# First turn of the windowed-attention stage: projections ahead of values, the rotation in pairs of groups; at the change of layers one exchange ahead of a weight load

## The chip, the core and the metric

The kernel runs on one core of one Trainium2 chip. The metric is the device time of one execution in microseconds (us). TensorE is called PE below, VectorE DVE, ScalarE ACT, GpSimd POOL and SyncE SP. SP issues all the transfers that matter here, from one queue in order.

## What is computed

The input is a sequence of 4096 tokens with 256 features. A normalised copy goes through three branches: a state-space convolution, a two-layer transformer with local attention, and, after a sum and another normalisation, a recurrence with exponential decay. The change is in the second, the transformer. One of its layers, cut to what matters:

```python
h = shift_token(x)                       # half of the features come from the token before
q, k, v = split(h @ wqkv)                # 8 heads of 64
q = l2norm(q) * qs; k = l2norm(k) * ksc
q = q * cos * scale + rotate_half(q) * sin * scale
k = k * cos / scale + rotate_half(k) * sin / scale
o = local_attention(q, k, v)             # windows of 128, each looks at itself and the one before
x = x + o @ wo
h = layernorm(shift_token(x)); h = h @ w1 + b1
a, g = split(h); x = x + (a * gelu(g)) @ w2 + b2
```

`rotate_half` swaps the two 32-row halves of each head (the sign is in the sine table). Here a feature is a partition, so that swap is a move between partitions, and the kernel does it by DMA.

## The kernel before

**Tiling and turns.** `stage_windows` works on chunks of 512 tokens. A turn `n` is one chunk in one layer: turns 0 to 7 are the first layer, 8 to 15 the second. A turn has an attention part (`attend`, 16 units of one window and one pair of heads) and a transform part (output product, layer norm, feed forward). The next turn's queries, keys and values are made inside the transform part of the turn before, woven in by hand. Turn 0 has no turn before it, so its queries, keys and values are made by straight code ahead of the loops: that is the first place the change touches.

**What a turn's queries and keys take.** Eight products `project(n, j)` of six 128x512 matmuls each (a float32 product by bf16 parts), in banks 2 + j % 4; j = 0, 1 are the queries of head pairs 0 and 1, j = 2, 3 the keys of these, j = 4 to 7 the same of pairs 2 and 3. Two j make a group g, four groups in all. ACT copies each product twice (`copies`: `raw` for the rotation, L1946, and its square into `raw2`, which is printed as end_loads, L1947). SP exchanges the halves of a group by four transfers (`exchange_halves`, L1351). DVE does, for each group, `with_cosines` (L1690), `with_sines` (L1696, waits for the exchange), `rotate` (L1702) and `scale_unit` (L1711 for queries, L1714 for keys), each on 128x1024. The norms come from PE `sum_squares` (L1438), ACT `norms` (L1953, L1956) and PE `spread_norms` (L1449), once per half of four products. The values are four more products of six matmuls (`values`, same lines L98 to L100), copied by ACT (L1930) into `V`. Only two groups' slots exist in `raw`, `halves_swapped` and `with_cos`, so group g + 2 has to wait for group g.

**The order before the loops.** Engines run their own instruction streams in program order and meet at semaphores. PE: values 0 to 3, then a wait for four constant loads, projections 0 to 3, sums of squares of half 0, projections 4 to 7, spread, sums and spread of half 1, and then a wait for all four groups (`unit_ready`) ahead of the first two score steps `first_scores(0, 0)` and `first_scores(0, 1)` (L1465). `project(n, j)` for j < 4 waits that V was copied out of its bank, for j >= 4 that projection j - 4 was. ACT: four copies of values, then the eight double copies, with `norms(0)` behind copy 4. DVE: shifted input, a wait for the constants, three small mask instructions (L1893 to L1896), the three that make `spread`, and then the groups one after another, each through all four steps. The first instruction of `attend` on DVE is `mask_and_top` (L1762, printed as masked<-banks), which stands behind the last `scale_unit` in DVE's stream.

**The change of layers.** Turn 7's transform part holds turn 8's queries and keys. SP's stream there: load of the next layer's qkv weights and of the first rope tables, then `sp.wait_ge(wo_done ...)` for turn 7's output product (turn 7 is the last that uses the old `wo`), the load of the new `wo` (512 KB), and then the four exchanges of turn 8. DVE's stream in `middle`: `with_cosines` of group 0, the first half of the output product's residual (L1809), `with_sines` of group 0, the second half of the residual, the sum (L1815) on which PE's mean (L1535) waits, the centring (L1817, L1819). In every other turn the exchange has no such wait ahead of it.

Of the kernel before, what the change touches and what calls it, by code (L numbers as in the profile page):

```python
# [1114 lines left out]
def stage_windows(nc, a, m, sem):  # L1115
# [16 lines left out]
    with ExitStack() as ctx:  # L1132
# [88 lines left out]
        EDGES, MASKS, COLUMNS, SPREAD = 5, 8, 10, 11  # L1221
# [54 lines left out]
        def now(eng, signal, turn, k=None):  # L1276
            eng.wait_ge(signal.sem, signal.at(turn, k))

# [35 lines left out]
        def _(sp):  # L1314
# [23 lines left out]
            def exchange_halves(turn):  # L1338

                for g in range(GROUPS):  # L1340
                    now(sp, raw_ready, turn, 2 * g + 2)
                    sp.sem_inc(sp_turn, 1)

                    if g >= 2:
                        now(sp, roped, turn, g - 1)
                    else:
                        earlier(sp, roped, turn, g + 3)
                    sp.sem_inc(sp_turn, 1)
                    for r in range(4):
                        to, source = slice(32 * r, 32 * r + 32), slice(32 * (r ^ 1), 32 * (r ^ 1) + 32)  # L1350
                        sp.dma_start(halves_swapped[to, slots(g), :], raw[source, slots(g), :]).then_inc(swapped[g % 2].sem, 16)  # L1351
# [8 lines left out]
            load_rope(0, 0)  # L1360
            load(mask_loaded[:, :], a["mask"], consts_in)
            load(starts[:, :, :], a["starts"], consts_in)
            load(pairs[:, :, :], a["pairs"], consts_in)
# [16 lines left out]
            load_rope(CHUNKS, 0)  # L1380
            sp.wait_ge(wo_done.sem, wo_done.at(CHUNKS - 1))
            load_parts(to_wo, to_w1, wo_in.sem)
            exchange_halves(CHUNKS)
# [19 lines left out]
        def _(pe):  # L1403
# [7 lines left out]
            def values(n, w):  # L1411

                if w == 0:
                    now(pe, shift_ready, n)
                for kt in range(KT):
                    last = product_of_parts(nc, ps[:, 2 + w, :], shifted_x(kt, w),
                                            lambda r: wqkv[:, r, kt, 2 * INNER:3 * INNER],
                                            start=(kt == 0), stop=(kt == KT - 1))
                last.then_inc(v_done.sem, 1)

            def project(n, j):

                if j < 4:
# [206 lines left out]
            for w in range(SUB):  # L1630
                values(0, w)
            pe.wait_ge(consts_in, 16 * N_CONSTS)
            for j in range(4):
                project(0, j)
            sum_squares(0, 0)
            for j in range(4, 2 * PAIRS):
                project(0, j)
            pe.wait_ge(made, SPREAD)
            spread_norms(0, 0)
            sum_squares(0, 1)  # L1640
            spread_norms(0, 1)
            now(pe, unit_ready, 0)
# [10 lines left out]
        def _(dve):  # L1653
# [63 lines left out]
            def queries_and_keys(n):  # L1717
                for g in range(GROUPS):
                    with_cosines(n, g)
                    with_sines(n, g)  # L1720
                    rotate(n, g)
                    scale_unit(n, g)
# [145 lines left out]
            def transform(n, chunk, layer, more=True):  # L1868
# [23 lines left out]
            dve.wait_ge(consts_in, 16 * N_CONSTS)  # L1892
            v.tensor_scalar(mask[:, :], mask_loaded[:, :], -1.0, None, ALU.mult).then_inc(made, 1)  # L1893
            v.tensor_scalar(mask_first[:, WINDOW:2 * WINDOW], mask_loaded[:, WINDOW:2 * WINDOW], -1.0, None, ALU.mult)\
                .then_inc(made, 1)
            v.memset(mask_first[:, 0:WINDOW], -MASKED).then_inc(made, 1)  # L1896
# [5 lines left out]
            dve.wait_ge(made, MASKS)  # L1902
            queries_and_keys(0)
# [17 lines left out]
        def _(act):  # L1921
            f = nc.scalar.activation

            def values(n, w, last_turn):
                if last_turn is not None:
# [6 lines left out]
            def queries_and_keys(n, loads, last_turn):  # L1932
# [25 lines left out]
                for j in range(2 * PAIRS):  # L1958
                    if last_turn is not None and j == 2:
                        values(n, SUB - 1, last_turn)  # L1960
                    copies(j)
# [4 lines left out]
                    if j == 4:  # L1966
# [91 lines left out]
            for w in range(SUB):  # L2058
                values(0, w, None)
# [557 lines left out]
```

## Time and profile before

| | |
|---|---|
| median of 3 runs | 1842.94 us (1842.74 to 1843.44) |
| the profiled execution | 1844.27 us, its span 1842.5 us |
| PE, DVE, ACT, POOL busy | 89%, 69%, 60%, 32% of the span |
| stage_windows begins, first score, first mask of turn 0 | 374.4, 415.23, 417.01 us |
| change of layers, transform part of turn 7 | about 981 to 1029 us |

All times in rows are microseconds from the start of the span. A timeline row reads: start, duration, engine, line, operation, what is written <- what is read, shape, count, and in brackets how long the engine sat idle before it and what released it. A windows row reads: the stretch, its length, the busy time (and count) of each engine, the granted share of TensorE's full clock (PEclk, 1.00 is 2.4 GHz and 0.50 is 1.2 GHz), the DMA share and GB/s. Several rows of one engine may overlap a little, since each instruction begins before the one ahead of it has drained.

### The profile page before, as it was taken

Reading aid. Unit: us, or ns where it says so; the run is one execution under the profiler, and the core shown is the slowest. Engines: PE = TensorE matmul, PEld = TensorE weight load, DVE = VectorE, ACT = ScalarE, POOL = GpSimd, SP = SyncE. Lnnn points to the kernel's source line nnn. Section 1 sums busy time; section 2 is a strip of 40 time slices with the busy share of each in tenths; the row PEclk is TensorE's granted clock in tenths of the full one; section 3 lists DMA queues with packets and bytes.
Section 4 is the critical chain, followed back from the end, with each engine's and each line's share of the span. In section 5 each row is a group of like instructions: output and inputs, shape, how many; then the busy total and the mean of one; then the engine's idle time right before and its main releaser. Section 6 shows DMA issues by size and latency. Waiting matters only on the chain. (4 is left out here: it accounts for less than half of the span.)

```text
span 1842.5 us, 35022 instructions
## 1 busy us (share of the span) xinstructions
PE 1642.9 (89%) x11012; PEld 884.5 (48%) x11128; DVE 1272.8 (69%) x2814; ACT 1111.0 (60%) x2406; POOL 589.2 (32%) x791
## 2 busy tenths in 40 slices
PE   3569999959999999999998999999999999788996
PEld 2534444415455454454553535445454454434665
DVE  7744544346868768677694876867769678439986
ACT  4824343436676667666675756766667666537773
POOL 0437575603325133142340513315134142410000
PEclk9889999979999999999999999999999999899998
DMA  3741313141221202213132221221312213410100
GB/s 100 201 133 52 104 52 98 47 103 36 58 46 23 63 17 57 46 23 68 23 81 58 76 58 23 57 46 23 68 23 46 46 27 80 81 35 23 61 32 35
DMA packets 77302, 107.13 MB, mean 58 GB/s; under 512 B 10856, under 2 KB 52920, under 8 KB 76984
## 3 DMA queue, kind: packets, MB, share of 16 engines
q1 hardware_dynamic: 75064, 102.16, 21.9%
q0 software_dynamic: 2176, 4.19, 1.3%
q8 instruction: 32, 0.52, 0.1%
q14 instruction: 30, 0.25, 0.0%
HBM read 57.70 MB, written 14.90 MB: 39 GB/s over the span
## 5 line engine op out<-in xcount | busy, mean ns | idle before, releaser
L2090 POOL TENSOR_SCALAR norm_work<-norm_work,inv_sums 128x256 f32<-128x256 f32 x512 | 259.0, 519 | 229.6 <-DVE inv_sums L1770 228.8
L1980 ACT ACTIVATE norm_work<-masked,neg_top 128x256 f32<-128x256 f32 x512 | 255.1, 499 | 91.0 <-DVE neg_top L1762 81.0
L2098 POOL TENSOR_TENSOR wide<-hidden,wide 128x512 bf16<-128x512 f32 x80 | 108.4, 1355 | 568.0 <-ACT wide L2024 568.0
L1762 DVE CUSTOM_DVE_ANT_0 masked<-banks,mask 128x256 f32<-128x256 f32 x496 | 188.2, 419 | 20.8 <-PE banks L1465 12.8
L1483 PE MATMUL banks<-ident,norm_work 128*128 128x128 f32 x1024 | 154.4, 283 | 26.3 <-POOL norm_work L2090 16.9
L100 PE MATMUL banks<-oT,layer_parts 128*128 128x512 bf16 x448 | 170.6, 381 | 0.8
L99 PE MATMUL banks<-oT,layer_parts 128*128 128x512 bf16 x432 | 164.7, 381 | 4.3 <-issue 2.3
L98 PE MATMUL banks<-oT,layer_parts 128*128 128x512 bf16 x432 | 165.0, 382 | 3.9 <-DVE oT L1835 3.9
L1483 PEld LDWEIGHTS banks<-ident,norm_work 128*128 128x128 f32 x1024 | 111.0, 141 | 77.1 <-POOL norm_work L2090 30.4
L1499 PE MATMUL banks<-wide,V 128*64 128x128 f32 x2048 | 140.5, 279 | 0.0
L1690 DVE TENSOR_TENSOR with_cos<-raw,rope 128x1024 f32<-128x1024 f32 x64 | 92.6, 1446 | 56.1 <-ACT raw L1946 56.1
L1499 PEld LDWEIGHTS banks<-wide,V 128*64 128x64 f32 x2048 | 109.5, 137 | 25.4 <-issue 25.3
L1465 PE MATMUL banks<-kT,q_hat 64*64 64x192 f32 x2048 | 114.0, 338 | 6.3 <-DVE kT L1714 6.3
L1696 DVE TENSOR_TENSOR halves_swapped<-halves_swapped,rope 128x1024 f32<-128x1024 f32 x64 | 82.5, 1290 | 36.5 <-DMA halves_swapped<-raw 36.4
L1095 POOL TENSOR_TENSOR hankel<-hg,hankel 128x512 bf16<-128x512 f32 x64 | 77.2, 1206 | 95.5 <-ACT hankel L1027 95.5
L1776 DVE COPY wide<-banks 128x512 f32<-128x512 f32 x128 | 87.5, 684 | 18.6 <-PE banks L1499 18.1
L1930 ACT ACTIVATE V<-banks 128x512 f32<-128x512 f32 x64 | 38.1, 596 | 100.6 <-PE banks L100 98.8
L98 PE MATMUL banks<-shifted,layer_parts 128*128 128x512 bf16 x256 | 97.6, 381 | 0.9
L99 PE MATMUL banks<-shifted,layer_parts 128*128 128x512 bf16 x256 | 97.4, 380 | 0.0
L1980 ACT ACTIVATION_READ_ACCUMULATOR norm_work<-masked,neg_top 128x1 f32 x512 | 96.1, 188 | 0.0
L100 PE MATMUL banks<-shifted,layer_parts 128*128 128x512 bf16 x240 | 91.5, 381 | 0.0
L1702 DVE TENSOR_TENSOR with_cos<-with_cos,halves_swapped 128x1024 f32<-128x1024 f32 x64 | 90.4, 1412 | 0.1
(332 smaller groups left out, 3563.3 us busy)
## 6 DMA issues: line engine op xcount, KB each, us to landing
halves_swapped<-raw SPq DMA_DIRECT2D x256, 128.0 KB, 2.3
rope<-in_rope SPq DMA_DIRECT2D x64, 256.0 KB, 4.8
late<-in_weights SPq DMA_DIRECT2D x16, 523.0 KB, 5.2
next_layer<-late SPq DMA_DIRECT2D x16, 261.5 KB, 3.9
tk_x<-in_x SPq DMA_DIRECT2D x8, 512.0 KB, 4.2
layer_parts<-lags SPq DMA_DIRECT2D x8, 512.0 KB, 7.8
gate_branch<-ACC SPq DMA_DIRECT2D x8, 512.0 KB, 3.1
end_loads<-in_x SPq DMA_DIRECT2D x8, 512.0 KB, 3.9
```

Source lines behind the costliest of these rows:

```text
L98: nc.tensor.matmul(out, w(HI), x(HI), start=start, stop=False)
L99: nc.tensor.matmul(out, w(LO), x(HI), start=False, stop=False)
L100: return nc.tensor.matmul(out, w(HI), x(LO), start=False, stop=stop)
L1465: last = mm(ps[queries, score_bank(d, e), i * 2 * WINDOW + keys.start:i * 2 * WINDOW + keys.stop], q_hat[rows, p, w * P + queries.start:w ...
L1483: last = turn_over(ps[:, 4 + u % 2, at:at + P], probs[:, u % (DEEP + 1), e, b * P:(b + 1) * P], m["ident"][:, :])
L1499: last = mm(ps[e * HEAD:(e + 1) * HEAD, 6 + w % 2, p * P:(p + 1) * P], V[:, w + b, h * HEAD:(h + 1) * HEAD], probsT[:, u % DEEP, e, b, :], ...
L1690: v.tensor_tensor(with_cos[:, slots(g), :], raw[:, slots(g), :], table(2 * (g % 2)), ALU.mult)\
L1702: v.tensor_tensor(with_cos[:, slots(g), :], with_cos[:, slots(g), :], halves_swapped[:, slots(g), :], ALU.add)\
L1762: v.tensor_tensor_reduce(masked(u, e), ps[:, bank, at:at + 2 * WINDOW], mask_first[:, :] if first and w == 0 else mask[:, :], 1.0, -MASKED ...
L1980: f(probs[:, u % (DEEP + 1), e, :], masked(u, e), ACT.Exp, scale=-1.0, bias=neg_top[:, u % DEEP, e:e + 1], accum_out=sums[:, w, h:h + 1]). ...
L2090: g.tensor_scalar(probs[:, u % (DEEP + 1), e, :], probs[:, u % (DEEP + 1), e, :], inv_sums[:, w, 2 * p + e:2 * p + e + 1], 1.0, ALU.mult, ...
L2098: g.tensor_tensor(hh[:, LO, j, :], hidden[:, j % 2, :], hh[:, HI, j, :], ALU.subtract)\
```

## The change

PE in turn 0: projections 0 to 3 come first, then values 0 and 1, the wait for the constants and the sums of half 0, values 2 and 3, the spread of half 0, projections 4 to 7, the sums and spread of half 1. The waits of `project` and `values` for their banks are turned round accordingly. The wait for all four groups ahead of the first scores goes; `first_scores(0, d)` waits for groups 2d and 2d + 1 alone, as it does by itself. ACT takes the values' copies between copies 3 and 4, around `norms(0)`. DVE takes two groups through cosines, sines and rotation step by step, and scales both at the end; the wait for the constants and the three mask instructions move from ahead of all groups to behind the first pair's rotation. SP loads `pairs` ahead of the masks. At the change of layers SP does the exchange of group 0 of turn 8 ahead of the wait for `wo_done` and the load of `wo`, and the other three behind it. The number of products, copies, exchanges and loads is the same.

```diff
-        EDGES, MASKS, COLUMNS, SPREAD = 5, 8, 10, 11
+        EDGES, COLUMNS, SPREAD, MASKS = 5, 7, 8, 11
...
-            def exchange_halves(turn):
-                for g in range(GROUPS):
+            def exchange_halves(turn, first=0, end=GROUPS):
+                for g in range(first, end):
                     now(sp, raw_ready, turn, 2 * g + 2)
...
             load_rope(0, 0)
+            load(pairs[:, :, :], a["pairs"], consts_in)
             load(mask_loaded[:, :], a["mask"], consts_in)
             load(starts[:, :, :], a["starts"], consts_in)
-            load(pairs[:, :, :], a["pairs"], consts_in)
...
             load_rope(CHUNKS, 0)
+            exchange_halves(CHUNKS, 0, 1)
             sp.wait_ge(wo_done.sem, wo_done.at(CHUNKS - 1))
             load_parts(to_wo, to_w1, wo_in.sem)
-            exchange_halves(CHUNKS)
+            exchange_halves(CHUNKS, 1)
...
             def values(n, w):
-                if w == 0:
+                if is_first(n):
+                    now(pe, raw_ready, n, w + 1)
+                    now(pe, raw2_ready, n, w + 1)
+                elif w == 0:
                     now(pe, shift_ready, n)
...
             def project(n, j):
-                if j < 4:
+                if is_first(n):
+                    if j == 0:
+                        now(pe, shift_ready, n)
+                    elif j >= 4:
+                        now(pe, v_ready, n, j - 3)
+                elif j < 4:
                     now(pe, v_ready, n, j + 1)
...
-            for w in range(SUB):
-                values(0, w)
-            pe.wait_ge(consts_in, 16 * N_CONSTS)
             for j in range(4):
                 project(0, j)
+            values(0, 0)
+            values(0, 1)
+            pe.wait_ge(consts_in, 16 * N_CONSTS)
             sum_squares(0, 0)
+            values(0, 2)
+            values(0, 3)
+            pe.wait_ge(made, SPREAD)
+            spread_norms(0, 0)
             for j in range(4, 2 * PAIRS):
                 project(0, j)
-            pe.wait_ge(made, SPREAD)
-            spread_norms(0, 0)
             sum_squares(0, 1)
             spread_norms(0, 1)
-            now(pe, unit_ready, 0)
             for d in range(EARLY // 2):
                 first_scores(0, d)
...
-            def queries_and_keys(n):
-                for g in range(GROUPS):
-                    with_cosines(n, g)
-                    with_sines(n, g)
-                    rotate(n, g)
-                    scale_unit(n, g)
+            def queries_and_keys(n, masks):
+                for pair in ((0, 1), (2, 3)):
+                    for step in (with_cosines, with_sines, rotate):
+                        for g in pair:
+                            step(n, g)
+                    if pair == (0, 1):
+                        masks()
+                    for g in pair:
+                        scale_unit(n, g)
...
+                    if is_first(n) and j == 4:
+                        values(n, 0, None)
+                        values(n, 1, None)
+                        norms(0)
+                        values(n, 2, None)
+                        values(n, 3, None)
                     copies(j)
...
-                    if j == 4:
+                    if j == 4 and not is_first(n):
                         norms(0)
...
-            for w in range(SUB):
-                values(0, w, None)
```

`masks()` is the wait for the constants and the three mask instructions, unchanged; `is_first(turn)` is true of the literal turn 0 alone.

## Rows read from the trace of the kernel before

**Rows 1.** The page, part 1: busy time and share of each engine.
```profile
PE 1642.9 (89%) x11012; PEld 884.5 (48%) x11128; DVE 1272.8 (69%) x2814; ACT 1111.0 (60%) x2406; POOL 589.2 (32%) x791
```
**Rows 2.** Windows (columns as above): first turn ahead of its scores, and its attention.
```profile
410.00:415.00 5.00, 0.00 (x0) 0.00 (x0) 4.93 (x5) 0.00 (x0) 0.00 (x0) 0.50 0.08 17
...
425.00:450.00 25.00, 23.69 (x274) 16.72 (x277) 15.97 (x63) 18.66 (x58) 13.10 (x26) 1.00 0.01 2
```
**Rows 3.** Timeline of DVE, first turn (columns as above).
```profile
383.19 0.29 DVE L1893 TENSOR_SCALAR mask<-mask_loaded 128x256 f32<-128x256 f32 x1 [5.51 <-DMA mean_of<-in_mean]
...
387.98 1.23 DVE L1690 TENSOR_TENSOR with_cos<-raw,rope 128x1024 f32<-128x1024 f32 x1 [3.88 <-ACT raw L1946]
392.33 1.22 DVE L1696 TENSOR_TENSOR halves_swapped<-halves_swapped,rope 128x1024 f32<-128x1024 f32 x1 [3.12 <-DMA halves_swapped<-raw]
...
398.58 1.22 DVE L1711 SCALAR_TENSOR_TENSOR q_hat<-banks,with_cos 128x1024 f32<-128x1024 f32 x1 [3.77 <-PE banks L1449]
...
409.07 1.23 DVE L1711 SCALAR_TENSOR_TENSOR q_hat<-banks,with_cos 128x1024 f32<-128x1024 f32 x1 [0.96 <-PE banks L1449]
...
413.86 1.22 DVE L1714 SCALAR_TENSOR_TENSOR kT<-banks,with_cos 128x1024 f32<-128x1024 f32 x1
417.01 0.42 DVE L1762 CUSTOM_DVE_ANT_0 masked<-banks,mask_first 128x256 f32<-128x256 f32 x1 [1.93 <-PE banks L1465]
```
**Rows 4.** Timeline of PE, first turn.
```profile
377.74 0.61 PE L98 MATMUL banks<-layer_parts,shifted 128*128 128x512 bf16 x1 [9.68 <-DVE shifted L1675]
...
384.37 0.38 PE L98 MATMUL banks<-shifted,layer_parts 128*128 128x512 bf16 x1
...
397.30 1.14 PE L1449 MATMUL banks<-rk,spread 32*128 32x512 f32 x8
...
415.23 2.84 PE L1465 MATMUL banks<-kT,q_hat 64*64 64x192 f32 x32 [6.29 <-DVE kT L1714]
```
**Rows 5.** Timeline of ACT, first turn: first copy of a value, first two of projections.
```profile
380.52 0.60 ACT L1930 ACTIVATE V<-banks 128x512 f32<-128x512 f32 x1 [4.66 <-PE banks L100]
...
385.93 0.69 ACT L1946 ACTIVATE raw<-banks,neg_q_col 128x512 f32<-128x512 f32 x1 [0.68 <-PE banks L100]
...
387.17 0.69 ACT L1946 ACTIVATE raw<-banks,neg_q_col 128x512 f32<-128x512 f32 x1
```
**Rows 6.** Timeline of SP's queue: exchange of group 0, first turn.
```profile
388.00 2.54 SPq L1351 DMA_DIRECT2D halves_swapped<-raw  x4
```
**Rows 7.** Timeline of DVE, change of layers.
```profile
981.18 1.22 DVE L1690 TENSOR_TENSOR with_cos<-raw,rope 128x1024 f32<-128x1024 f32 x1 [3.45 <-ACT raw L1946]
...
992.21 1.23 DVE L1696 TENSOR_TENSOR halves_swapped<-halves_swapped,rope 128x1024 f32<-128x1024 f32 x1 [8.45 <-DMA halves_swapped<-raw]
...
1029.39 0.43 DVE L1762 CUSTOM_DVE_ANT_0 masked<-banks,mask_first 128x256 f32<-128x256 f32 x1
```
**Rows 8.** Timeline of DVE, the same steps one turn earlier.
```profile
906.15 1.22 DVE L1690 TENSOR_TENSOR with_cos<-raw,rope 128x1024 f32<-128x1024 f32 x1 [3.46 <-ACT raw L1946]
...
910.48 1.23 DVE L1696 TENSOR_TENSOR halves_swapped<-halves_swapped,rope 128x1024 f32<-128x1024 f32 x1 [1.77 <-DMA halves_swapped<-raw]
...
945.87 0.42 DVE L1762 CUSTOM_DVE_ANT_0 masked<-banks,mask 128x256 f32<-128x256 f32 x1
```
**Rows 9.** Timeline of SP's queue, change of layers.
```profile
985.58 0.59 SPq L1316 DMA_DIRECT2D layer_parts<-next_layer  x1
986.37 2.49 SPq L1351 DMA_DIRECT2D halves_swapped<-raw  x4
```
**Rows 10.** Tile halves_swapped, time to landing: 980 to 991 us, then 905 to 915.
```profile
DMA to landing us min/median/max: 3.9/4.0/4.1
...
DMA to landing us min/median/max: 2.3/2.3/2.4
```
**Rows 11.** Timeline of PE: the mean's matmuls, change of layers, then a turn earlier.
```profile
994.82 2.08 PE L1535 MATMUL banks<-rs,mean_of 128*128 128x512 f32 x2 [6.67 <-DVE rs L1815]
...
913.09 1.13 PE L1535 MATMUL banks<-rs,mean_of 128*128 128x512 f32 x2
```

More of the change, by code:

```diff
@@ L1277, in now, with is_first @@
             eng.wait_ge(signal.sem, signal.at(turn, k))
+        def is_first(turn):
+            return isinstance(turn, int) and turn == 0
         def is_key(j):
@@ L1891, in _ @@
             dve.wait_ge(filled, 3)
[L1892 to L1896, printed above, removed]
             v.tensor_reduce(spread_cols[:, 0:1], m["ident"][:, 0:P:32], AX, ALU.add).then_inc(made, 1)
@@ L1901, in _, with masks @@
                           spread_cols[:, :].rearrange("p (e o) -> p e o", o=1).to_broadcast([P, 2, HEAD])).then_inc(made, 1)
-            dve.wait_ge(made, MASKS)
-            queries_and_keys(0)
+            def masks():
+                dve.wait_ge(consts_in, 16 * N_CONSTS)
+                v.tensor_scalar(mask[:, :], mask_loaded[:, :], -1.0, None, ALU.mult).then_inc(made, 1)
+                v.tensor_scalar(mask_first[:, WINDOW:2 * WINDOW], mask_loaded[:, WINDOW:2 * WINDOW], -1.0, None, ALU.mult)\
+                    .then_inc(made, 1)
+                v.memset(mask_first[:, 0:WINDOW], -MASKED).then_inc(made, 1)
+                dve.wait_ge(made, MASKS)
+            queries_and_keys(0, masks)
             attend(0, 1, 0, first=True)
@@ L1924, in values @@
             def values(n, w, last_turn):
-                if last_turn is not None:
+                if not is_first(n):
                     now(act, o_done, last_turn, min(PAIRS * (w + 2), UNITS))
```

## The prediction

> **What bounds the kernel now.** I read the shares first: PE is busy 89% of the span [rows 1], so most of the run is close to PE's limit and an edit away from PE's holes is worth little. Then I looked for stretches where PE stands still, by windows of 5 us. There are two that this change touches. Between 410 and 415 us PE does nothing, the granted clock is 0.50 of full (1.2 GHz), and DVE alone works, 4.93 of 5 us [rows 2]. The second is the change of layers, where PE waits 6.67 us ahead of the mean [rows 11]. Then I read each engine's timeline through both.
>
> In the first turn the waits follow a chain. PE's first product starts at 377.74, but it is of the values, which nobody needs before the attention; the first projection is at 384.37, behind 24 matmuls [rows 4]. ACT's second copy of a projection is at 387.17, DVE's first cosines at 387.98, and its sines wait 3.12 us more for the exchange [rows 3, 5]. Group 0 is scaled at 398.58, after 3.77 us for the spread norms, which PE does behind projections 4 to 7. From there DVE is nearly full: 12 instructions later, at 413.86, it scales the last group, with one wait of 0.96 us, so a step of DVE costs (15.28 - 0.96) / 12 = 1.19 us. The first mask comes at 417.01, since the scores wait for all groups [rows 3, 4].
>
> At the change of layers the sines wait 8.45 us for the exchange [rows 7]; a turn earlier the same wait is 1.77 us [rows 8]. The exchange is issued at 986.37, 5.19 us behind the cosines, because it stands behind the load of `wo` at 985.58 [rows 9]; its transfers then take 4.0 us to land and not 2.3 [rows 10].
>
> **First turn, worked out.** I run the new order by hand. The end point is the first mask, since from there on the work is the same.
>
> PE and ACT. The projections take the values' place, so their copies take the values' times: copy 0 at 380.52 [rows 5]. PE's first seven matmuls are at the low clock (six end at 380.5, the later 18 take until 384.4, 0.216 each, 1.30 us a product) [rows 4, 5]. Product 1 still has one slow matmul, so copy 1 follows at 382.0, then 383.3 and 384.6 at 1.30 apart (ACT itself needs 1.24 for the two halves of a copy, 385.93 to 387.17), and `raw` takes 0.69 [rows 5]. So the first pair's raw is there at 382.7 (before 387.86), the second's at 385.3. PE goes on with values 0 and 1 to 387.0, sums of half 0 to 388.0 (eight matmuls, about as long as the spread's eight, 1.14 [rows 4]), values 2 and 3 to 390.6. ACT's norms are two more instructions, some 0.7 each like `raw`, and done by 389.6, so the spread runs 390.6 to 391.7 (1.14 [rows 4]) and is seen by DVE 1.28 after its start, at 391.9 (397.30 to 398.58 before). Projections 4 to 7 run 391.7 to 396.9, and ACT, 1.56 behind each start (384.37 to 385.93 [rows 4, 5]), has raw for group 2 at 395.2 and for group 3 at 397.8. Their squares end at 398.3, sums to 399.4, norms to 400.9, spread to 402.1.
>
> SP. An exchange takes 4.33 us from its first issue to DVE's sines (388.00 to 392.33 [rows 3, 6]), and occupies the queue for 2.54. Issued at 382.8, 385.4, 395.3 and 397.9, the four let DVE start at 387.1, 389.7, 399.7 and 402.3.
>
> DVE. Cosines of groups 0 and 1 at 382.8 and 385.4; sines at 387.1 and 389.7; rotations 390.9 and 392.0; the masks from 393.1, 0.6 us (the first is 0.29 long; the constants were there at 383.1 [rows 3], so the moved wait costs nothing, ten us of cover); scaling 393.8 and 394.9. Cosines of 2 and 3 at 396.1 and, waiting for raw, 397.9; sines 399.7 and 402.3, both waiting for the exchange; rotations 403.4 and 404.5; scaling 405.7 and 406.8, done at 408.0. The scores of groups 0 and 1 run at 402.1 on PE, long before, so the first mask follows at 408.1. The gain is 417.01 - 408.1 = **8.9 us**: 7.1 because the last scaling ends at 408.0 and not 415.08, and 1.8 because DVE no longer waits for the first score. The second score step starts at 408.2 and, at the low clock that stands in that place today [rows 2], needs some 1.8 us until its unit can be masked (415.23 to 417.01 [rows 3, 4]). In front of that DVE has four masks of 0.42 and a wait for ACT's first sums, so the step is hidden, though only just; uncovered it would cost a few tenths.
>
> What is late next is the exchange of group 3, behind PE's projections 4 to 7. Bounds: if every exchange landed as slowly as those beside a weight load, 1.7 later [rows 10], the sines of groups 1 and 3 would each push DVE: group 1 has 1.4 of slack ahead of the raw of group 3, so only the last counts, 1.7, and 7.2 us remain. That is one end. The other: in the attention of turn 0 the clock is low at first, which the fewer and shorter holes could spare; up to 1 us, 9.9. I take 8.9: no weight load stands ahead of any exchange here, so the 2.3 of the turn without one is the nearer row [rows 10].
>
> SP's other work there: the loads behind the exchanges (last weights, next rope) come 5 to 8 us earlier and are wanted a whole attention later. Loading `pairs` first changes nothing, the waits are for all four constants. Price if that cover went: none in reach, as the last constant has 3.9 us before PE's sums at 387.0.
>
> **Change of layers, worked out.** Group 0's raw is there at 981.1, SP has nothing else to do until `wo_done` at 985.5, so the exchange goes at 981.2 and lands as a turn earlier, 4.33 behind the cosines. To see what that is worth, hold the two turns side by side: cosines at 981.18 and 906.15, 75.03 apart; first mask at 1029.39 and 945.87, 83.52 apart [rows 7, 8]. The turn with the weight load is 8.49 us longer from there, and it does the same work. 8.45 - 1.77 = 6.68 of it is the longer wait; the other 1.8 is the low clock after PE's idle: the mean takes 2.08 and not 1.13 [rows 11], and the products behind it are slow for as long again. With the exchange in time both should go: **8.5 us**, and 6.7 if the clock stayed. The moved exchange is four issues, 2.5 us of SP, done at 983.7; the load of `wo` is still released by `wo_done` and goes where it goes now, with its product a whole attention away.
>
> The Trainium skill bears on this (DMA: Bandwidth & Descriptors, Queues, rings and completion order): each DMA engine consumes one queue's descriptors in ring order, so a transfer behind a large load waits for it. By that rule, the 4.0 us against 2.3 agrees. The rule also speaks against the new order: the load now stands ahead of exchange 1, and if it were still in the rings then, that exchange would be slowed in group 0's place.
>
> By the rows that exchange comes six us behind the load (group 1's raw waits for the mean and two more copies, 11 us behind the cosines of group 0, so near 992), and the load, issued at 985.6, should be gone; if it is not, up to 1.7 us come back, which the range holds.
>
> **Sum.** 8.9 + 8.5 = 17.4 us. The span of 1842.5 becomes 1825.1, the profiled execution's 1844.27 becomes 1826.9, and the median of the runs shown, 1842.94 (the profiled one is 1.3 above it), becomes **1825.5**.
>
> **Rivals.** (a) The terms are right and a size is short: exchange 3 lands late, or PE's clock stays low behind the change of layers, so 7.2 or 6.7 stand for a term: 1842.94 - 15.6 = 1827.3, with both 1829.0. For it: four exchanges issued nearly back to back are new in the first turn. Against: SP spaces them 0.6 us apart whatever it does. (b) More: the attention of turn 0 loses its low clock at the start, 1824.5. (c) One part does not do what it says: something else holds the sines at the change of layers, or the scores of turn 0: only 8.5 or 8.9 comes, 1834. Against: the turn earlier shows that place without the load, and every wait of the first turn is named in the rows. (d) Slower: the clock. PE's work in the first turn is now cut by more small waits (for squares, for norms, for the copies of values). If the clock stayed at 0.50 from 380 us until the attention's end, 41 projection matmuls would cost 0.21 us more each, 9 us, and the attention, busy 23.69 of 25 us at full clock [rows 2], some 22 more: 31 - 17.4 = 13.8 us slower, 1857. It decides from where the low clock outlasts the products (9) and over a third of that attention (8 of 22). Against: PE is fed without a hole over 1.4 us from 377.7 to 399, and the worst hole of today, 6.29 us ahead of the scores [rows 4], shrinks to 4.4. The Trainium skill (TensorE: Matmul & The Clock Gate, What's actually happening) says that the low clock is the state at rest and activity releases it; by that rule (b) is as near as (d), and the sum stands.
>
> **Chances.** Forecast, 1824 to 1827: 0.70. (a) 0.16, (b) 0.06, (c) 0.05, (d) 0.02, and 0.01 that both parts are swallowed. 0.2% is 3.7 us, about what a measurement of this kernel can tell from no change; all cases but (d) and the last are beyond it: faster 0.97, same 0.01, slower 0.02. The range takes in (a) and (b) with both bounds: 1823 to 1830.
>
> **What would show it.** In the changed profile: first projection's copy at 380.5; DVE's first cosines near 382.8, last scaling ending near 408.0, first mask near 408.1, no wait for a score ahead of it; waits of some 0.5 and 1.4 us ahead of the sines of groups 2 and 3. At the change of layers: exchange issued with the cosines and ahead of the load, the sines' wait 1.8 and not 8.45, the mean 1.13 us long, 39.7 us from the cosines to the next turn's first mask instead of 48.2. I am wrong if the last scaling of turn 0 ends past 410, if the attention behind it grows, or if the wait ahead of the mean stays with another releaser.

## The result, and the profile after

| | before | after |
|---|---|---|
| median | 1843.15 us (1842.74 to 1843.44, 4 runs) | 1825.59 us (1825.05 to 1826.48, 4 runs) |
| ratio | | 0.9898, 95% interval 0.9885 to 0.991 |
| profiled execution, its span | 1844.27, 1842.5 us | 1826.03, 1824.3 us |
| PE, DVE, ACT busy | 89, 69, 60% | 90, 70, 61% |

The change saves 17.6 us, 1.0%. All ratios here and below are of executions in the fast state; two in the slow state, 2008.6 us of the kernel before and 3385.65 us of `e6_kept_warm`, count in no ratio. The timeline of DVE in the first turn of the changed kernel, against [rows 3]:

```profile
375.46 1.22 DVE L1689 TENSOR_TENSOR shifted<-XT,shifted 128x1024 bf16<-128x1024 f32 x1
...
381.74 1.23 DVE L1704 TENSOR_TENSOR with_cos<-raw,rope 128x1024 f32<-128x1024 f32 x1 [4.66 <-ACT raw L1966]
384.27 1.23 DVE L1704 TENSOR_TENSOR with_cos<-raw,rope 128x1024 f32<-128x1024 f32 x1 [1.30 <-ACT raw L1966]
386.10 1.23 DVE L1710 TENSOR_TENSOR halves_swapped<-halves_swapped,rope 128x1024 f32<-128x1024 f32 x1 [0.61 <-DMA halves_swapped<-raw]
388.66 1.23 DVE L1710 TENSOR_TENSOR halves_swapped<-halves_swapped,rope 128x1024 f32<-128x1024 f32 x1 [1.33 <-DMA halves_swapped<-raw]
...
392.67 1.23 DVE L1725 SCALAR_TENSOR_TENSOR q_hat<-banks,with_cos 128x1024 f32<-128x1024 f32 x1
...
396.93 1.22 DVE L1704 TENSOR_TENSOR with_cos<-raw,rope 128x1024 f32<-128x1024 f32 x1 [0.77 <-ACT raw L1966]
398.65 1.22 DVE L1710 TENSOR_TENSOR halves_swapped<-halves_swapped,rope 128x1024 f32<-128x1024 f32 x1 [0.49 <-DMA halves_swapped<-raw]
401.27 1.23 DVE L1710 TENSOR_TENSOR halves_swapped<-halves_swapped,rope 128x1024 f32<-128x1024 f32 x1 [1.40 <-DMA halves_swapped<-raw]
...
405.82 1.21 DVE L1728 SCALAR_TENSOR_TENSOR kT<-banks,with_cos 128x1024 f32<-128x1024 f32 x1
406.95 0.41 DVE L1779 CUSTOM_DVE_ANT_0 masked<-banks,mask_first 128x256 f32<-128x256 f32 x1
```

The reader should see three things. The stage began 1.0 us earlier in this execution, in code that did not change, so times are to be read against its own start. The last step of the shifted input is the mark: 375.46 here, and in the kernel before:

```profile
376.46 1.22 DVE L1675 TENSOR_TENSOR shifted<-XT,shifted 128x1024 bf16<-128x1024 f32 x1
```

From that mark to turn 0's first mask it took 417.01 - 376.46 = 40.55 us before and takes 406.95 - 375.46 = 31.49 now. Second, no wait stands ahead of the first mask any more (1.93 us before). Third, three waits are left behind the first pair: 0.77 for ACT's copy ahead of group 3's cosines, and for the exchanges 0.49 ahead of group 2's sines and 1.40 ahead of group 3's.

The change of layers, DVE, against [rows 7]:

```profile
971.09 1.23 DVE L1704 TENSOR_TENSOR with_cos<-raw,rope 128x1024 f32<-128x1024 f32 x1 [3.45 <-ACT raw L1966]
...
975.37 1.23 DVE L1710 TENSOR_TENSOR halves_swapped<-halves_swapped,rope 128x1024 f32<-128x1024 f32 x1 [1.71 <-DMA halves_swapped<-raw]
...
985.29 1.42 DVE L1846 SCALAR_TENSOR_TENSOR norm_work<-norm_work,ff_cols,rs 128x512 f32<-128x512 f32 x2 [0.70 <-ACT rs L2039]
987.66 1.23 DVE L1710 TENSOR_TENSOR halves_swapped<-halves_swapped,rope 128x1024 f32<-128x1024 f32 x1 [0.95 <-DMA halves_swapped<-raw]
...
1010.79 0.42 DVE L1779 CUSTOM_DVE_ANT_0 masked<-banks,mask_first 128x256 f32<-128x256 f32 x1
```

SP's queue and PE's mean there, against [rows 9, 11]:

```profile
971.17 2.44 SPq L1355 DMA_DIRECT2D halves_swapped<-raw  x4
975.48 0.61 SPq L1320 DMA_DIRECT2D layer_parts<-next_layer  x1
```
```profile
977.98 1.12 PE L1548 MATMUL banks<-rs,mean_of 128*128 128x512 f32 x2
```

The exchange goes with the cosines and ahead of the load, the sines wait 1.71 and not 8.45, PE has no hole ahead of the mean, and from the cosines to turn 8's first mask it is 1010.79 - 971.09 = 39.70 us and not 48.21. A new wait of 0.95 us stands ahead of group 1's sines.

Put together from these rows, the span of 1842.5 became 1824.3: 1.0 from the part ahead of the stage, 9.06 in the first turn, 8.51 at the change of layers, and 0.4 given back elsewhere.

### The profile page after: what moved, and what is told of

It reads as the page before. It is cut to its first block and busy times, and to the rows that moved or that the text cites. A ratio compares the mean times of both kernels' runs of the same rounds, so it can differ in the third digit from the quotient of the medians.

```text
span 1824.3 us, 35020 instructions
## 1 busy us (share of the span) xinstructions
PE 1638.1 (90%) x11012; PEld 882.0 (48%) x11128; DVE 1272.1 (70%) x2814; ACT 1110.1 (61%) x2406; POOL 588.0 (32%) x791
```

## The experiments

Between executions the part ahead of the stage, the same code in all, differs by several us (the mark stands at 374.57 in one trace and at 379.97 in another), and that is more than some of the effects asked for. One kernel by itself shows such a spread: the four executions of `e8_load_behind_two` took 1826.14, 1826.53, 1830.96 and 1831.25 us. So I read each kernel by three stretches of DVE's timeline in its own trace: **S1**, from the mark to turn 0's first mask; **A**, from there to turn 1's first cosines; **S2**, from turn 8's first cosines to its first mask. The rest of the kernel between and behind them varies by 0.6 and 1.9 us over all traces. The last column is the ratio to the kernel before, of the same call.

| kernel | mark | S1 | A | S2 | median, before's | ratio (95%) |
|---|---|---|---|---|---|---|
| before | 376.46 | 40.55 | 35.35 | 48.21 | 1843.15 | |
| after | 375.46 | 31.49 | 35.51 | 39.70 | 1825.59, 1843.15 | 0.9898 (0.9885 to 0.991) |
| e1_first_turn | 376.27 | 31.42 | 35.56 | 49.12 | 1836.93, 1845.52 | 0.9954 (0.9939 to 0.997) |
| e2_exchange | 376.34 | 40.53 | 35.34 | 39.69 | 1837.77, 1845.52 | 0.9957 (0.9941 to 0.9974) |
| e3_groups_single | 378.64 | 32.51 | 35.53 | 39.73 | 1831.03, 1845.52 | 0.9916 (0.9897 to 0.9935) |
| e4_pairs_only | 374.57 | 35.53 | 36.70 | 48.46 | 1842.0, 1845.52 | 0.9979 (0.9968 to 0.9989) |
| e5_wait_all | 379.97 | 33.93 | 36.22 | 39.76 | 1833.12, 1843.99 | 0.9927 (0.9902 to 0.9953) |
| e6_kept_warm | 376.98 | 41.34 | 36.29 | 46.75 | 1843.87, 1843.99 | 0.9994 (0.9984 to 1.0004) |
| e7_values_last | 375.57 | 28.36 | 35.51 | 39.67 | 1823.51, 1843.99 | 0.989 (0.9873 to 0.9908) |
| e8_load_behind_two | 379.84 | 31.74 | 35.50 | 39.77 | 1828.74, 1843.99 | 0.991 (0.9888 to 0.9933) |
| e10_changed_again | 375.96 | 31.38 | 35.52 | 39.81 | 1827.73, 1845.52 | 0.9901 (0.9885 to 0.9918) |
| e9_values_last_own_bank | 375.77 | 27.98 | 35.53 | 39.99 | 1826.16, 1845.52 | 0.9891 (0.9874 to 0.9907) |
| e11_values_last_pairs | 374.74 | 28.49 | 36.64 | 39.66 | 1825.13, 1845.52 | 0.9887 (0.987 to 0.9903) |

### The two parts by themselves

The theory: two independent terms, 8.9 and 8.5. The rivals: a part that does nothing, or one effect that serves both. `e1_first_turn` is the changed kernel with the exchange back at its place:

```diff
-            exchange_halves(CHUNKS, 0, 1)
             sp.wait_ge(wo_done.sem, wo_done.at(CHUNKS - 1))
             load_parts(to_wo, to_w1, wo_in.sem)
-            exchange_halves(CHUNKS, 1)
+            exchange_halves(CHUNKS)
```

> The changed kernel with the exchange at the change of layers back behind the load of wo: the first turn's part alone. By the sum it gives 8.9 us of the 17.4, so about 1834.2 against 1843.1 of before. In the profile the first mask of turn 0 stands 31.5 us behind the end of the shifted input's preparation as in the changed kernel, and the stretch from turn 8's first cosines to its first mask is 48.2 us as before. If the two parts helped each other (one clock effect for both), it would give clearly less or more than 8.9.

`e2_exchange` is the kernel before with just these lines the other way round.

> The kernel before with only group 0's exchange moved ahead of the load of wo. By the sum 8.5 us less, about 1834.6, with 39.7 us from turn 8's cosines to its first mask and the mean at 1.13 us. If only the wait itself (6.7) came back and the clock stayed low, 1836.4.

Measured: `e1_first_turn` is 8.6 us and `e2_exchange` 7.8 us faster than before, 16.3 together, where the changed kernel on its chip was 17.6 faster and in a later call 17.8. The 1.3 us between these are within the spread of executions; what settles the question is the stretches. By the traces S1 falls by 9.13 in the one and not at all in the other, S2 by 8.52 in the second. In the first S2 is 49.12, 0.9 more than before: the mean is as slow as before (2.07) and the low clock lasts longer behind it, nine matmuls at 0.43 us apart where the kernel before had four. S2 without the late exchange is 39.70; of the 9.42 above it here 6.64 are the wait (8.35 against 1.71) and 2.8 the clock, against 1.8 in the kernel before's trace. Its rows:

```profile
985.60 2.07 PE L1547 MATMUL banks<-rs,mean_of 128*128 128x512 f32 x2 [6.57 <-DVE rs L1831]
987.46 0.63 PE L98 MATMUL banks<-shifted,layer_parts 128*128 128x512 bf16 x1
...
990.88 0.59 PE L100 MATMUL banks<-shifted,layer_parts 128*128 128x512 bf16 x1
```

So the terms are separate and each is what the working said; no part does nothing.

### What in the first turn does it: the order of PE, or the pairs on DVE

`e3_groups_single` is the changed kernel with DVE taking the groups singly:

```diff
-                for pair in ((0, 1), (2, 3)):
-                    for step in (with_cosines, with_sines, rotate):
-                        for g in pair:
-                            step(n, g)
-                    if pair == (0, 1):
-                        masks()
-                    for g in pair:
-                        scale_unit(n, g)
+                for g in range(GROUPS):
+                    for step in (with_cosines, with_sines, rotate):
+                        step(n, g)
+                    if g == 0:
+                        masks()
+                    scale_unit(n, g)
```

> The changed kernel, but in the first turn DVE takes one group after another as before (cosines, sines, rotation, scaling; the masks behind group 0's rotation). Theory: the order of PE's products is what counts and the pairing only fills waits that are there anyway. Group 0 can be scaled when its spread norms come (391.0 in the changed kernel's time), twelve steps of 1.19 follow with one wait of 0.5 for an exchange, so the last scaling starts at 405.8, as in the changed kernel: no change against it, within 0.3 us, about 1825.6. Rival: the pairing is what hides the exchanges, and without it a wait stands ahead of each group's sines, 2 to 4 us slower, 1827.6 to 1829.6.

Measured: S1 is 32.51, 1.0 above the changed kernel and 8.0 below the kernel before. The median is 14.5 us below before's, 3.3 short of what the changed kernel gains over the same kernel in the later call, which taken alone would be the rival's figure; but the mark stands at 378.64, 3.2 later than in the changed kernel's trace, so medians can't settle this one. Where the 1.0 lies, the rows show:

```profile
385.63 1.23 DVE L1704 TENSOR_TENSOR with_cos<-raw,rope 128x1024 f32<-128x1024 f32 x1 [5.37 <-ACT raw L1964]
...
394.92 1.23 DVE L1725 SCALAR_TENSOR_TENSOR q_hat<-banks,with_cos 128x1024 f32<-128x1024 f32 x1 [1.97 <-PE banks L1462]
...
402.53 1.23 DVE L1710 TENSOR_TENSOR halves_swapped<-halves_swapped,rope 128x1024 f32<-128x1024 f32 x1 [0.47 <-DMA halves_swapped<-raw]
...
405.23 1.23 DVE L1725 SCALAR_TENSOR_TENSOR q_hat<-banks,with_cos 128x1024 f32<-128x1024 f32 x1 [0.21 <-PE banks L1462]
...
411.15 0.41 DVE L1777 CUSTOM_DVE_ANT_0 masked<-banks,mask_first 128x256 f32<-128x256 f32 x1
```

The first cosines are already 385.63 - 378.64 = 6.99 behind the mark, against 6.28 in the changed kernel: 0.7 of it is there before DVE's order can matter. What is left for the order is 0.3, with the expected wait of 0.47 ahead of group 2's sines and none ahead of group 3's. The rival's 2 to 4 us are not there. With PE's order changed the pairing is worth about 0.3 us in these two traces.

They differ in one thing more, the spread of half 1, here and in the changed kernel:

```profile
403.95 1.14 PE L1462 MATMUL banks<-rk,spread 32*128 32x512 f32 x8 [1.56 <-ACT rk L1974]
```
```profile
400.07 2.09 PE L1462 MATMUL banks<-rk,spread 32*128 32x512 f32 x8 [1.56 <-ACT rk L1976]
```

Taken singly, group 2 is scaled as soon as this spread is there (0.21 of wait, 1.28 us behind its start); in pairs DVE comes to it 4.62 us behind the start. Had the spread taken 2.09 us here too, DVE would have waited 0.95 longer, so I estimate the pairing at up to 1.2 us in an execution where the spread is slow.

`e4_pairs_only` is the opposite half: the kernel before with DVE in pairs and nothing else.

> The kernel before with only the pairing on DVE in the first turn (masks ahead of it, values ahead of projections, the wait for all groups kept, the exchange at its old place). Worked through in before's times: rotations of groups 0 and 1 at 396.0 and 397.2, group 0 scaled at 398.6 as before since the spread comes then, but group 1 right behind it, the last scaling ends at 410.4 and not 415.1: 4.7 us less, about 1838.4. If the pairing were worth nothing by itself: 1843.1.

Measured: S1 falls by 5.02 to 35.53 (expected 4.7), so the pairing by itself is worth a good half of S1's gain. But A grows to 36.70, 1.35 more than before, and the median gains 3.5. Its rows of DVE, and of PE behind it:

```profile
396.74 1.22 DVE L1711 SCALAR_TENSOR_TENSOR q_hat<-banks,with_cos 128x1024 f32<-128x1024 f32 x1 [0.20 <-PE banks L1449]
...
406.95 1.22 DVE L1714 SCALAR_TENSOR_TENSOR kT<-banks,with_cos 128x1024 f32<-128x1024 f32 x1
410.10 0.42 DVE L1763 CUSTOM_DVE_ANT_0 masked<-banks,mask_first 128x256 f32<-128x256 f32 x1 [1.93 <-PE banks L1465]
```
```profile
408.32 2.84 PE L1465 MATMUL banks<-kT,q_hat 64*64 64x192 f32 x32 [7.12 <-DVE kT L1714]
...
414.54 1.56 PE L1465 MATMUL banks<-kT,q_hat 64*64 64x192 f32 x16
```

The two edits overlap: either fills DVE's waits ahead of the late norms, 5.0 alone for the pairs, and together 9.1. An edit's worth next to another can't be read off its worth alone. A's 1.35 us are the clock: the third score step, 1.56 us for 16 matmuls here, took 0.99 in the kernel before and takes 0.88 at full clock, and matmuls are slow until 10.1 us behind the first mask. How far the low clock reaches into the attention differs between traces of the same code: the kernel before has an A of 35.35, and `e6_kept_warm`, which is the same program up to there, has 36.29. So I don't put it down to the edit.

`e5_wait_all` puts one line back, `now(pe, unit_ready, 0)` ahead of the first scores.

> The changed kernel with the wait for all four groups ahead of the first scores put back. Then DVE's first mask waits for the first score again, 1.8 to 1.9 us behind the last scaling: the stretch from the last step of the shifted input (DVE) to the first mask grows from 31.5 to 33.3 us, and the kernel is 1.8 us slower than the changed one. If the early scores only moved PE's work and bought nothing, the stretch stays at 31.5.

```profile
410.76 1.22 DVE L1729 SCALAR_TENSOR_TENSOR kT<-banks,with_cos 128x1024 f32<-128x1024 f32 x1
413.90 0.42 DVE L1780 CUSTOM_DVE_ANT_0 masked<-banks,mask_first 128x256 f32<-128x256 f32 x1 [1.93 <-PE banks L1478]
```

From the last scaling to the first mask it is 3.14 us, in the changed kernel 1.13: 2.0 for the wait, expected 1.8. S1 is 33.93, 2.4 more; the other 0.4 is there before (the last scaling is 30.79 behind the mark, 30.36 in the changed kernel). A is 0.7 longer, the low clock reaching 8.8 us behind the first mask and not 7.3; the longer hole ahead of the scores (5.4 us, not 3.5) can't be the whole of it, since `e3_groups_single` has a hole of 5.48 us there and an A of 35.53; what else it is stays open. Early scores are worth 2.0 us in this place.

### The clock at the change of layers

Of the 8.51 us the wait is 8.45 - 1.71 = 6.74; I had put the other 1.8 down to the clock from a comparison of two turns. `e6_kept_warm` tests it by itself, in the kernel before:

```diff
                     project(n + 1, 2)
+                if isinstance(n, int) and n == CHUNKS - 1:
+                    now(pe, s_masked, n)
+                    for i in range(28):
+                        mm(ps[:, 1, :], wqkv[:, HI, 1, 0:P], shifted[:, HI, 1, 0:CHUNK], start=True, stop=True)
                 mean(n)
```

> The kernel before with 28 extra matmuls of 128x512 bf16 into a free bank (they compute nothing that is used) ahead of the mean of turn 7, where PE waits 6.67 us for the late exchange. They take 28 x 0.216 = 6.0 us inside that wait. Theory: of the 8.5 us of the change of layers 1.8 are the low clock behind that hole; with PE kept busy the mean takes 1.13 and not 2.08 us and the stretch from turn 8's cosines to its first mask falls from 48.2 to 46.4, 1.8 us less in all. Rival: the low clock costs nothing there, the stretch stays at 48.2.

```profile
990.22 6.23 PE L1620 MATMUL banks<-shifted,layer_parts 128*128 128x512 bf16 x28
997.38 1.12 PE L1535 MATMUL banks<-rs,mean_of 128*128 128x512 f32 x2 [0.93 <-DVE rs L1819]
```
```profile
994.78 1.23 DVE L1700 TENSOR_TENSOR halves_swapped<-halves_swapped,rope 128x1024 f32<-128x1024 f32 x1 [8.78 <-DMA halves_swapped<-raw]
```

The mean takes 1.12 and not 2.08, and S2 falls from 48.21 to 46.75 although the wait for the exchange is 8.78, 0.33 longer than before: 1.46 + 0.33 = 1.8 us, the expected figure, gained by matmuls whose results nobody uses. It is also what the slow rows add up to: 0.95 for the mean and four matmuls at 0.21 more each. And 46.75 is 7.05 above the changed kernel's 39.70, just the longer wait (8.78 - 1.71 = 7.07), with nothing left for the clock. The whole kernel's ratio shows nothing (S1 and A were 0.8 and 0.9 longer in this trace, ten of PE's first matmuls being at the low clock, where the kernel before has seven), so the finding rests on the stretch.

### The new wait of 0.95 us

In the changed kernel group 1's exchange at the change of layers was late. The Trainium skill (DMA: Bandwidth & Descriptors, Queues, rings and completion order) says that one queue's descriptors are consumed in ring order, which had made the load of `wo` ahead of it the suspect. `e8_load_behind_two` moves that load behind this exchange too: `exchange_halves(CHUNKS, 0, 2)` ahead of it, `exchange_halves(CHUNKS, 2)` behind.

> The changed kernel with the load of wo behind the exchanges of groups 0 and 1 of turn 8, not behind group 0's alone. In the changed kernel the sines of group 1 wait 0.95 us for a transfer, which no turn without the load shows. If the load is what slows that exchange, the wait goes; since the stretch to the first mask is 39.7 us already, that of a turn without any load, the time stays within 0.3 us of the changed kernel's. Rival: those 0.95 us are on the path, and the stretch falls to 38.8.

The wait stays, 1.03 us, and so does S2 (39.77). So the load is not the cause, and ring order behind it is not what made this exchange late; the issue is. The exchange of group 1 in `e8_load_behind_two`, by its line in the window 984 to 990 us, and the DMA queues there:

```profile
L1355 SPq DMA_DIRECT2D halves_swapped<-raw x4: 507/592/1832, 986.9 to 988.7; - x4
DMA to landing us min/median/max: 2.3/3.1/3.6
```
```profile
q8 instruction: 1, 0.02, 1.5%
```

One of the four issues takes 1.83 us and not 0.59, and a packet of the instruction queue moves in the same window. The changed kernel shows the same pair (1.76 us, and a packet). All nine kernels with the moved exchange have a wait ahead of group 1's sines. In eight of them one issue is long, 1.44 to 2.05 us, and the wait is each time 0.81 us less than that issue, 0.63 to 1.24; so the late issue is what DVE waits for. In the ninth, `e11_values_last_pairs`, no issue is long and the wait is 0.58.

Why the issue is late was not tested. That SP waits for its instructions is a reading of the coincidence with the packet, and the traces speak against it as the whole story: the kernel before, `e1_first_turn`, `e4_pairs_only` and `e11_values_last_pairs` have such a packet beside this exchange and no issue over 0.60 us. The wait costs little: S2 is 39.70 with 0.95 of it, and the same stretch a turn earlier, without it, 945.87 - 906.15 = 39.72 [rows 8]. DVE makes it up ahead of the first hidden tile, where it waits for ACT. With the longest wait, 1.24 in `e9_values_last_own_bank`, S2 is 39.99, so there up to 0.3 us is not made up.

### What is late next

The prediction named the exchange of group 3, behind PE's projections 4 to 7, as late next, and the rows after show 0.49 and 1.40 us for the two last exchanges. The values are still ahead of those projections. `e7_values_last` puts all four values behind all projections:

```diff
             for j in range(4):
                 project(0, j)
+            project(0, 4)
+            pe.wait_ge(consts_in, 16 * N_CONSTS)
+            sum_squares(0, 0)
+            project(0, 5)
+            project(0, 6)
+            pe.wait_ge(made, SPREAD)
+            spread_norms(0, 0)
+            project(0, 7)
             values(0, 0)
             values(0, 1)
-            pe.wait_ge(consts_in, 16 * N_CONSTS)
-            sum_squares(0, 0)
+            sum_squares(0, 1)
             values(0, 2)
             values(0, 3)
-            pe.wait_ge(made, SPREAD)
-            spread_norms(0, 0)
-            for j in range(4, 2 * PAIRS):
-                project(0, j)
-            sum_squares(0, 1)
             spread_norms(0, 1)
+            now(pe, v_ready, 0)
```

The waits of `project` and `values` change with it, ACT copies the values behind the last norms, and DVE's order changes too: it rotates group 0 ahead of group 1's sines, and takes group 2 through sines, rotation and scaling ahead of group 3's sines.

> A version beyond the changed kernel: in the first turn all eight projections ahead of all four values, whose copies go behind the last norms on ACT; DVE rotates group 0 ahead of group 1's sines, so that SP can exchange group 2 sooner. If what is late in the changed kernel is the exchange of groups 2 and 3 behind values and PE's projections, DVE works through its sixteen steps without those waits: last scaling ends at 404.7 in before's time and not 408.0, the stretch to the first mask is 28.1 us and not 31.5, 3.3 us less than the changed kernel. Rival: DVE's steps and the copies that now wait for the exchanges on ACT bound it already, and it gains under 1 us.

In this kernel the second value is written in bank 3 ahead of the sums of half 1, which overwrite it before ACT has copied it, so one window's values are not the reference's; its time is read for the order. S1 is 28.36, 3.1 less than the changed kernel. `e9_values_last_own_bank` mends that: the values go to banks 2, 4, 5 and 3, the last behind ACT's reading of the norms.

> Values last as in e7_values_last, but with the values in banks 2, 4, 5 and 3 in that order, so that none lies in the bank of the second half's norms (3) before ACT has read these. DVE rotates group 0 ahead of group 1's sines. The stretch to the first mask is 28.3 us as in e7_values_last, 3.1 us less than the changed kernel. Rival: the last value now waits for the norms and holds up the spread of half 1 behind it on PE, and DVE's scaling of groups 2 and 3 with it; then over 29.

`e11_values_last_pairs` is the same with DVE's order of the changed kernel, and `e10_changed_again` is the changed kernel on their chip.

> As e9_values_last_own_bank, but with DVE's order of the changed kernel (both groups' sines ahead of both rotations). Then group 0 is rotated 1.3 us later, exchanges of groups 2 and 3 are issued near 391 and 393.5 in before's time and land at 395.3 and 397.8, where DVE wants them at 398.4 and 399.6. So DVE's order is worth nothing once the values are last: 28.3 us within 0.3. Rival: the exchanges are on the path again, and it falls back by a part of the 3.1 us.

> The changed kernel once more, beside the two below on one chip. 31.5 us from the last step of the shifted input to turn 0's first mask, 39.7 us from turn 8's cosines to its first mask, 17.4 us less than the kernel before. The part ahead of the stage is the same code as before and may differ from run to run.

```profile
394.18 2.35 DVE L1712 TENSOR_TENSOR with_cos<-raw,rope 128x1024 f32<-128x1024 f32 x2
396.44 1.22 DVE L1718 TENSOR_TENSOR halves_swapped<-halves_swapped,rope 128x1024 f32<-128x1024 f32 x1
397.69 1.22 DVE L1724 TENSOR_TENSOR with_cos<-with_cos,halves_swapped 128x1024 f32<-128x1024 f32 x1
...
402.60 1.22 DVE L1736 SCALAR_TENSOR_TENSOR kT<-banks,with_cos 128x1024 f32<-128x1024 f32 x1
403.75 0.41 DVE L1796 CUSTOM_DVE_ANT_0 masked<-banks,mask_first 128x256 f32<-128x256 f32 x1
```

These are DVE's rows of `e9_values_last_own_bank`: from the cosines of groups 2 and 3 to the first mask there is no wait left in brackets. S1 is 27.98, and 28.49 in `e11_values_last_pairs`, against 31.38 in `e10_changed_again`: 3.4 and 2.9 us, expected 3.1. The 0.5 between the two is DVE's order: rotating group 0 ahead of group 1's sines fills the wait for the second exchange (1.36 in `e11_values_last_pairs`), and costs a part of it back in the second pair, where a step that needs the one before it starts 1.25 us behind it (396.44 to 397.69) and not 1.13. I had expected no difference. The waits left in `e9_values_last_own_bank` stand in the first pair: 4.59 and 1.30 for ACT's copies, 0.62 for the first exchange. These and DVE's own sixteen steps set S1 now. A is 1.1 longer in `e11_values_last_pairs`, by the low clock once more. The medians are 1826.16 and 1825.13 against 1827.73, a gain of 1.6 and 2.6, of the expected sign and below the 3.1; the intervals of the ratios overlap, so that either beats the changed kernel is shown in the stretch S1 and only likely in the whole.

## Why the prediction was right, and where a step was off

The time, 1825.59, lies on the forecast of 1825.5, and faster was forecast. That they agree within 0.1 us is luck: the kernel before itself had medians of 1843.15 to 1845.52 and the changed kernel of 1825.59 and 1827.73, and its profiled execution was forecast at 1826.9 and took 1826.03, with 1.0 us gained ahead of the stage, in code that did not change. What was right is the difference, 17.4 forecast and 17.6 and 17.8 measured, and the mechanism behind it. By its steps:

- **Projections take the values' place.** Copy 0, cosines, exchanges, scaling: each was at the predicted time, once the 1.0 us of the earlier start is taken off: cosines 381.74 (predicted 382.8 less 1.0), group 2's sines 398.65 (399.7), last scaling's start 405.82 (406.8), first mask 406.95 (408.1). The waits that were forecast ahead of the last two groups' sines, 0.5 and 1.4, are 0.49 and 1.40. Term: 8.9, measured 9.06 and, by `e1_first_turn`, 9.13.
- **The scores behind their groups.** 1.8, measured 2.0 in `e5_wait_all`.
- **The spread of half 1** was put at 1.14 us and done at 402.1, or 401.1 with the earlier start taken off. It began at 400.07 and took 2.09 in the changed kernel, at the low clock. This is the step that missed: the forecast had PE wait some 1.5 us for the norms and still priced the spread as half 0's, though half 1's took 2.09 in the kernel before (406.85). The holes ahead of it were 1.26 and 1.56 us. They don't decide it alone: with the same two holes it took 2.09 in `e1_first_turn` and `e10_changed_again`, 1.86 in `e8_load_behind_two`, 1.67 in `e5_wait_all` and 1.14 in `e3_groups_single`. Why it differs is open. It was hidden behind DVE, as was the second score step, so the miss cost nothing. What the forecast said of PE's feed did hold: no hole over 1.4 us up to the sums of half 1 (1.26 at most), and 3.54 us ahead of the second score step, against 4.4 forecast.
- **What the pairing gives.** The prediction gave it no price apart from PE's order. Beside the new order it is about 0.3 us, by estimate up to 1.2 where the spread is slow, and alone 5.0.
- **The change of layers.** 8.5 predicted from one turn laid beside another, 8.51 measured, in the two parts that were forecast: the wait, 6.74 by the rows (6.68 forecast), and the clock, 1.8 by `e6_kept_warm`. That the clock's part came out at 1.8 hangs on the execution that was laid beside: in `e1_first_turn` it was 2.8.
- **Exchange 1 beside the moved load.** The reading that the load would be gone by then was right; that the exchange would then be on time was not, DVE waited 0.95 for it because of one long issue, off the path.
- **Rivals.** (a) did not come: no term was short. (b), an attention of turn 0 without its low clock, did not come either, A is 35.51 against 35.35. (c) is excluded by `e1_first_turn` and `e2_exchange`. (d), a low clock through products and attention, is seen only in its small form, A of 36.2 to 36.7 us in some executions.

## What to carry to other kernels

Before loops take over there is a stretch where one chain sets everything, and it can be run through by hand from the rows of the kernel before: start of each engine's step is the latest of its operand, its buffer and its own last step. Where a stall happens once in a repeating pattern, lay the turn with the stall beside a turn without it: the difference prices the stall with all that hangs on it, here 6.7 us of wait and 1.8 us of clock (2.8 in another execution). And where runs differ by more than the effect in code that is the same, measure the stretch from a mark in the trace, not the whole.

## What the runs showed of the hardware

- A hole of 6.67 us on PE cost more than itself: the mean behind it took 2.08 us and not 1.13, and four matmuls behind it ran at the lower level (1.2 GHz), 1.8 us in all; in another execution it was nine, 2.8 us. Filling the hole with 28 matmuls whose results nobody uses brought the 1.8 us back.
- Short holes can do it too, and need not: behind holes of 1.26 and 1.56 us with 1.07 us of work between them, eight small matmuls took 2.09 us in three traces, 1.86 and 1.67 in two and 1.14, their time at full clock, in one.
- How long PE stays at the lower level behind a hole differs between traces, and with it S1 and A. A was 35.3 to 35.6 us in nine traces and 36.2 to 36.7 in four (`e4_pairs_only`, `e5_wait_all`, `e6_kept_warm`, `e11_values_last_pairs`); in those the low clock reached 8.8 to 10.1 us behind the first mask, in the changed kernel 7.3. The Trainium skill (TensorE: Matmul & The Clock Gate, What's actually happening) calls it run-variable how many matmuls at a kernel's start are slow. The traces agree for this stage's start: behind waits of 9.68 and 9.67 us seven of PE's first matmuls are slow in the kernel before and ten in `e6_kept_warm`, the same code up to there.
- An exchange of a group (four transfers of 128 KB between partitions) takes its issues, 0.59 us each, and its landing, 2.3; behind a load of 512 KB issued 0.8 us ahead of it the landing is 4.0. Behind one issued 6.8 us ahead the load is not felt: the landing has a median of 3.1 with it ahead (changed kernel) and of 3.1 with it moved behind (`e8_load_behind_two`).
- One issue on SP took 1.44 to 2.05 us and not 0.59 in the straight code at the change of layers, in eight of the nine traces with the moved exchange. A packet of the instruction queue stood beside it each time, but also in four traces where no issue was long.
